# One order of transfers, a finer first half and fp32 rank-16 products in a four-layer chain on one core

## The chip, the core and the metric

The kernel runs on one core of one Trainium2 chip. The metric is the device time of one execution in microseconds (us). The engines are TensorE (PE; its weight loads are shown apart, as PEld), VectorE (DVE), ScalarE (ACT), GpSimd (POOL) and SyncE (SP, which only issues transfers here). Each runs its own instructions in the order in which they are written and waits on semaphores for the others.

## What is computed

The input is x of 32 batches, 32 positions and 128 features, all in fp32. Four layers follow, each added to its input:

```python
x = x + L0(x, zX, zY, zR)           # second differences along positions and features, plus zR*x*(1-x)
x = x + L1(x, subject)              # x @ W[subject].T + b[subject]: one of 8 matrices 128x128 per batch
x = x + L2(x, subject)              # relu(x wi' + rank-16 common + rank-16 expert), then the same with wo; 128 -> 512 -> 128
x = x + L3(x, kind)                 # scores tanh(x W1 + b1) v, one of three masks, softmax, pooled rows / count
```

The common rank-16 terms are folded into wi and wo on the chip (`wi = base + 2 * a'b`). The eight experts' rank-16 factors stand side by side as 128 columns: the product with all of them is taken ("low" on the way in, "mid" on the way out), the columns of other experts are set to zero by a mask `expert`, and the result goes through the second factor.

## The kernel before

**Layout.** Features lie on partitions, tokens (batch, position) on the free axis: 1024 tokens, in two chunks of 512 (c = 0 and 1). One PSUM bank holds 128x512 fp32 values. For L0 and L1 the work goes by parts (`PARTS`, L42): two quarters of 256 tokens and one half of 512.

**Products in three terms.** Outside the small ones, a product of L2 is done as three fp32r matmuls: values and weights are split into a high part (an ACT copy to fp32r) and a low part (a subtraction), and `products` (L655) issues high x high (L652), low weights x high (L653) and, behind a wait for the low part of the values, high weights x low (L660). The names tell the parts: x2h, x2l, wih, wil, a1h, a1l (the experts' first factor in), b1h, b1l (second), a2h, a2l and b2h, b2l (the same on the way out), lowh, lowl, midh, midl, hh, hl (the hidden values after relu).

**Transfers.** SP issues eight loads in the order of L214 to L221: the first half of x, w_subject with an identity, common, w_in, b_in, the second half of x, w_out, pool_in. ACT issues `first` (the z's and the second-difference matrix, L356), POOL issues `ids` (L243).

**L0** (DVE, POOL, PE). POOL computes `grow` and `rest` (L233, L235), DVE `near` (L426, L428), `along` (L434), `across` from PE's second difference (L670, L440), then react, sums and x1 (L447, L450, L453). POOL adds the bias (x1b, L241).

**L1.** The subject's matrix is copied to wb, batch by batch, by ACT (L308) and, for the three batches of HELP, by POOL (L255), at an offset that is read from `words` (L202). `subject(u)` (L679) has x1 of a batch as weights (32 columns) and wb as the moving operand (128 columns), so that y comes out with tokens on rows; ACT copies it out (`copy_y`, L312), PE turns it (`turn_y`, L692, L698), DVE adds it to x1b (`add_x2`, L455, L458), and ACT and DVE split x2 (L317, L464).

**L2.** For the first chunk: `down` (low), `base` (wi), `pick_low` (L466, L470), the split of low (L321, L476), `lora` (L731), then ACT's relu (L325) and DVE's `relu_rest` (L480), `to_mid` and `to_out` (L745, L755), `pick_mid` and its split (L487, L330, L493), `up` (L763), `add_x3` (L499). In between stand L1 of the second half (subject(2), subject(3)) and, after it, the second chunk.

**L3** goes in three steps (`STEPS`, L161): mask, attend, score, softmax, pooled, and the three stores of L225.

The order on each engine is written out by hand: SP L213 to L226, POOL L243 to L300, ACT L356 to L415, DVE L546 to L645, PE L810 to L923. PE begins with eight matmuls on zeros, `keep_warm(WARM)` (L811).

Of the kernel before, what the change touches and what calls it, by code (L numbers as in the profile page):

```python
# [20 lines left out]
GU = G // NU  # L21
# [3 lines left out]
ROWS = 32  # L25
HELP = 3
# [5 lines left out]
def columns(**widths):  # L32
# [9 lines left out]
PARTS = [(0, BU), (BU, BU), (2 * BU, 2 * BU)]  # L42
WARM = 8
IDS, N_IDS = columns(subject=B, mask=G, power=B)
FIRST, N_FIRST = columns(zX=B, zY=B, zR=B, row=1, expert=1, second=D)
SUBJECT, N_SUBJECT = columns(w=E * D, ident=P)
# [6 lines left out]


SEMAPHORES = [
    "d_x0", "d_ids", "d_common", "d_x1", "d_wout", "d_pool", "res_ready", "d_out", "grow_ready", "rest_ready",
    "x1_ready", "x1b_ready", "et_zeroed", "d_first", "centre_ready", "d_win", "a1h_ready", "a1l_ready",
    "bias_ready", "d_bin", "b1h_ready", "b1l_ready", "a2h_ready", "a2l_ready", "type_ready", "pen_part_ready",
    "pen_sum_ready", "pen_ready", "wb_ready", "y_done", "y_ready", "x2_ready", "x2h_ready", "low_ready",
    "lowh_ready", "hid_done", "hh_ready", "attn_done", "attn_ready", "x3n_done", "x3n_ready", "sd_ready",  # L60
    "e_ready", "d_wsub", "warm_ready", "words_ready", "wi_ready", "wih_ready", "wo_ready", "woh_ready",
    "near_ready", "along_ready", "second_done", "across_ready", "react_ready", "sums_ready", "yt_done",
    "x2l_ready", "low_done", "lowl_ready", "hl_ready", "mid_done", "mid_ready", "midh_ready", "midl_ready", "b2h_ready", "b2l_ready", "out_done", "x3_ready",
    "score_done", "smax_ready", "et_ready", "esum_ready", "den_ready", "rden_ready", "pooled_done",
    "zeros_ready", "centre_t_ready", "prod_ready", "hot_ready", "wi_done", "bias_done", "expert_ready", "scaled_ready", "res_first", "wo_common_ready", "wb_helped",
    "wil_ready", "wo_done", "wol_ready", "cnt_part_ready", "cnt_sum_ready", "cnt_ready",
# [3 lines left out]
def program(nc, ids, first, x_t, w_subject, common, w_in, b_in, w_out, pool_in, out):  # L70
    with ExitStack() as ctx:
# [3 lines left out]
        def sem(name):  # L75
# [3 lines left out]
        ids_sb = sb("ids_sb", [P, N_IDS], I32)  # L79
        first_sb = sb("first_sb", [P, N_FIRST])  # L80
        x = sb("x", [P, B, S])
        wsub = sb("wsub", [P, N_SUBJECT])
        com = sb("com", [ROWS, N_COMMON])
# [11 lines left out]
        centre_t = sb("centre_t", [P, B])  # L95
        centre = sb("centre", [P, B])
        near = sb("near", [P, B, S])
        along = sb("along", [P, B, S])
        grow = sb("grow", [P, B, S])
        rest = sb("rest", [P, B, S])  # L100
        react = sb("react", [P, B, S])
        across = sb("across", [P, B, S])
        sums = sb("sums", [P, B, S])
# [4 lines left out]
        hot = sb("hot", [ROWS, B])  # L108
# [4 lines left out]
        y = sb("y", [P, G, D])  # L113
# [5 lines left out]
        a1h, a1l = sb("a1h", [P, E * R], F32R), sb("a1l", [P, E * R], F32R)  # L119
        b1h, b1l = sb("b1h", [P, F], F32R), sb("b1l", [P, F], F32R)  # L120
        wi, wih, wil = sb("wi", [P, F]), sb("wih", [P, F], F32R), sb("wil", [P, F], F32R)
        wo_common = sb("wo_common", [P, K * D])
        wo, woh, wol = sb("wo", [P, K * D]), sb("woh", [P, K * D], F32R), sb("wol", [P, K * D], F32R)
        a2h, a2l = sb("a2h", [P, K * E * R], F32R), sb("a2l", [P, K * E * R], F32R)
        b2h, b2l = sb("b2h", [P, D], F32R), sb("b2l", [P, D], F32R)
# [3 lines left out]
        mid, midh, midl = sb("mid", [P, NC * T]), sb("midh", [P, NC * T], F32R), sb("midl", [P, NC * T], F32R)  # L129
# [23 lines left out]
        PS_DIFF = [bank[0], bank[1], bank[5]]  # L153
        PS_YT = [bank[0], bank[1], bank[0], bank[1]]
        PS_Y = [bank[2], bank[3], bank[3], bank[3]]

        PS_HID = [bank[i] for i in (4, 2, 5, 1, 4, 2, 5, 4)]
        PS_LOW = [bank[6], bank[3]]
        PS_WARM, PS_WI, PS_WO, PS_BIAS = bank[5], bank[4], bank[7], bank[6]

        STEPS = [dict(g0=0, n=GC, out=bank[7], mid=bank[6], attn=bank[0], turn=bank[1], score=bank[3],  # L161
                      pool=[bank[2], bank[5]]),
                 dict(g0=GC, n=GC // 2, out=bank[7], mid=bank[6], attn=bank[0], turn=bank[1], score=bank[5],
                      pool=[bank[0]]),
                 dict(g0=GC + GC // 2, n=GC // 2, out=bank[4], mid=bank[2], attn=bank[3], turn=bank[6], score=bank[7],
# [18 lines left out]
        def batches(u):  # L184
            return slice(BU * u, BU * (u + 1))

        def part(i):
            return slice(PARTS[i][0], PARTS[i][0] + PARTS[i][1])

        def tokens(u):  # L190
            return slice(TU * u, TU * (u + 1))
# [21 lines left out]
        def _(sp):  # L213
            sp.dma_start(x[:, 0:B // 2], by_batch(x_t[:, 0:T])).then_inc(s["d_x0"], 16)  # L214
# [4 lines left out]
            sp.dma_start(x[:, B // 2:B], by_batch(x_t[:, T:2 * T])).then_inc(s["d_x1"], 16)  # L219
# [9 lines left out]
        def _(pool):  # L229
            def rate(i):  # L230

                bs = part(i)
                pool.tensor_tensor(grow[:, bs], x[:, bs], over_batch(zR[:, bs]), ALU.mult).then_inc(s["grow_ready"], 1)  # L233
                pool.wait_ge(s["grow_ready"], i + 1)
                pool.tensor_tensor(rest[:, bs], over_batch(centre[:, bs]), grow[:, bs], ALU.subtract)\  # L235
                    .then_inc(s["rest_ready"], 1)

            def add_bias(i):
                bs = part(i)
# [6 lines left out]
            (word,) = load_words(pool, 1, 2)  # L246
            helped = [(b, place(pool, word, b)) for b in range(2 * BU - HELP, 2 * BU)]
            pool.wait_ge(s["d_first"], 16)
            pool.wait_ge(s["centre_ready"], 1)
            pool.wait_ge(s["d_x0"], 16)  # L250
            rate(0)
            rate(1)
            pool.wait_ge(s["d_wsub"], 16)
            for b, at in helped:
                last = pool.tensor_copy(wb[:, b], wsub[:, bass.ds(at, D)])  # L255
            last.then_inc(s["wb_helped"], 1)
            pool.wait_ge(s["bias_ready"], 1)
            add_bias(0)
            add_bias(1)
            pool.wait_ge(s["d_win"], 16)  # L260
            pool.wait_ge(s["a1h_ready"], 1)
            pool.tensor_tensor(a1l[:], win[:, W_IN["a"]], f32(a1h[:]), ALU.subtract).then_inc(s["a1l_ready"], 1)
            pool.wait_ge(s["wih_ready"], 1)
            for h in range(2):
                cols = slice(F // 2 * h, F // 2 * (h + 1))
                pool.tensor_tensor(wil[:, cols], wi[:, cols], f32(wih[:, cols]), ALU.subtract).then_inc(s["wil_ready"], 1)
# [3 lines left out]
            pool.wait_ge(s["d_x1"], 16)  # L270
            rate(2)
# [3 lines left out]

            pool.wait_ge(s["wo_common_ready"], 1)
            pool.tensor_tensor(wo[:], wo_common[:], wout[:, W_OUT["base"]], ALU.add).then_inc(s["wo_ready"], 1)
            add_bias(2)
# [14 lines left out]
            pool.wait_ge(s["b2h_ready"], 1)  # L293
            pool.tensor_tensor(b2l[:], wout[:, W_OUT["b"]], f32(b2h[:]), ALU.subtract).then_inc(s["b2l_ready"], 1)

# [7 lines left out]
        def _(act):  # L303
            def gather(b0, b1):

                for b in range(b0, b1):
                    at = place(act, loaded[b // WORD], b)
                    act.copy(wb[:, b], wsub[:, bass.ds(at, D)]).then_inc(s["wb_ready"], 1)  # L308

            def copy_y(u):  # L310
                act.wait_ge(s["y_done"], u + 1)
                act.copy(y[:, GU * u:GU * (u + 1)], PS_Y[u][:, 0:TU].rearrange("p (g d) -> p g d", g=GU))\  # L312
                    .then_inc(s["y_ready"], 1)

            def split_x2(u):
                act.wait_ge(s["x2_ready"], u + 1)
                act.copy(x2h[:, tokens(u)], x2[:, tokens(u)]).then_inc(s["x2h_ready"], 1)  # L317

            def split_low(c):
                act.wait_ge(s["low_ready"], c + 1)  # L320
                act.copy(lowh[:, T * c:T * (c + 1)], low[:, T * c:T * (c + 1)]).then_inc(s["lowh_ready"], 1)  # L321
# [35 lines left out]

# [639 lines left out]
```

## Time and profile before

| | us |
|---|---|
| three runs | 59.87, 59.62, 59.71; median 59.71 |
| span of the profiled execution, first to last instruction | 57.4 |
| median less span | 2.3 |
| PE busy | 47.7 (83% of the span) |
| PE weight loads busy | 38.9 (68%) |
| DVE busy | 40.1 (70%) |
| ACT busy | 24.7 (43%) |
| POOL busy | 22.7 (40%) |
| DMA, chain that ended last | 8% of the span |

The profiled execution is known by its span alone, not by a time of its own; the three runs lie 2.2 to 2.5 us above it. Busy time counts an engine's instructions. PE's ends are modelled, so the step from one matmul's start to the next one's says more than the duration. The granted clock is 1.00 for 2.4 GHz and 0.50 for 1.2 GHz.

### The profile page before, as it was taken

Reading aid. Unit: us, or ns where it says so; the run is one execution under the profiler, and the core shown is the slowest. Engines: PE = TensorE matmul, PEld = TensorE weight load, DVE = VectorE, ACT = ScalarE, POOL = GpSimd, SP = SyncE. Lnnn points to the kernel's source line nnn. Section 1 sums busy time; section 2 is a strip of 40 time slices with the busy share of each in tenths; the row PEclk is TensorE's granted clock in tenths of the full one; section 3 lists DMA queues with packets and bytes.
Section 4 is the critical chain, followed back from the end, with each engine's and each line's share of the span. In section 5 each row is a group of like instructions: output and inputs, shape, how many; then the busy total and the mean of one; then the engine's idle time right before and its main releaser. Section 6 shows DMA issues by size and latency. Waiting matters only on the chain.

```text
span 57.4 us, 1023 instructions
## 1 busy us (share of the span) xinstructions
PE 47.7 (83%) x312; PEld 38.9 (68%) x312; DVE 40.1 (70%) x97; ACT 24.7 (43%) x72; POOL 22.7 (40%) x32
## 2 busy tenths in 40 slices
PE   2999780299999999299999999999999999994400
PEld 2998320278688997185668888877899998883300
DVE  1000799999949999999894789508369763579940
ACT  1800039733369439079954035046750142296000
POOL 2900079947939999407998300000000000007300
PEclk9999998555555699999999999999999999999999
DMA  0599997000000000000000000000000000000062
GB/s 0 155 420 321 308 406 305 9 6 0 0 0 0 0 0 11 0 0 0 0 0 0 6 0 0 0 0 0 11 0 0 0 0 0 0 0 0 31 242 92
DMA packets 1668, 3.33 MB, mean 58 GB/s; under 512 B 208, under 2 KB 720, under 8 KB 1664
## 3 DMA queue, kind: packets, MB, share of 16 engines
q1 hardware_dynamic: 1488, 3.13, 15.3%
q10 hardware_dynamic: 144, 0.12, 0.7%
q8 instruction: 2, 0.03, 0.2%
q0 software_dynamic: 32, 0.04, 0.2%
q14 instruction: 2, 0.02, 0.1%
HBM read 2.76 MB, written 0.52 MB: 57 GB/s over the span
## 4 chain that ended last, share of the span: by engine, by line
PE 54%; DVE 28%; DMA 8%; issue 4%; DVEq 1%; ACT 0%; POOLq 0%
PE bank L660 13%; PE bank L652 12%; PE bank L653 12%; DMA ids_sb<-ids 8%; PE bank L688 6%; DVE x2l L464 4%; DVE et L519 3%; DVE lowl L476 3%; PE bank L676 3%; PE bank L698 3%; DVE along L434 2%; DVE near L426 2%; PE bank L789 2%; PE bank L670 1%; DVE sums L450 1%
## 5 line engine op out<-in xcount | busy, mean ns | idle before, releaser
L300 POOL TENSOR_TENSOR res<-scaled,x3n 128x256 f32<-128x256 f32 x2 | 1.4, 722 | 20.0 <-ACT scaled L353 20.0
L308 ACT COPY wb<-wsub 128x128 f32 x29 | 6.6, 300 | 5.7 <-issue 5.7
L480 DVE SCALAR_TENSOR_TENSOR hl<-bank,hh 128x512 fp32r<-128x512 f32 x8 | 5.4, 686 | 2.9 <-ACT hh L325 2.9
L325 ACT ACTIVATE hh<-bank 128x512 fp32r<-128x512 f32 x8 | 4.7, 601 | 5.9 <-PE bank L660 5.8
L688 PE MATMUL bank<-wb,x 128*32 128x128 f32 x64 | 3.5, 349 | 2.8 <-DVE x L453 2.8
L688 PEld LDWEIGHTS bank<-wb,x 128*32 128x32 f32 x64 | 2.0, 134 | 4.4 <-ACT wb L308 4.0
L665 PE MATMUL bank<-zeros 128*128 128x128 f32 x16 | 3.8, 432 | 1.1 <-DVE zeros L546 1.1
L233 POOL TENSOR_TENSOR grow<-x,first_sb 128x256 f32<-128x256 f32 (+1 forms) x3 | 2.6, 860 | 4.6 <-DVE centre L562 4.6
L665 PEld LDWEIGHTS bank<-zeros 128*128 128x128 f32 x16 | 3.5, 331 | 1.1 <-DVE zeros L546 1.1
L652 PE MATMUL bank<-hh,woh 128*128 128x256 f32 (+1 forms) x12 | 4.2, 349 | 0.0
L806 PE MATMUL bank<-x3n,et 128*128 128x128 f32 x16 | 2.9, 295 | 1.4 <-DVE et L519 1.3
L330 ACT CAST midh<-mid 128x256 fp32r<-128x256 f32 (+1 forms) x3 | 1.4, 477 | 6.0 <-DVE mid L487 6.0
L652 PE MATMUL bank<-hh,a2h 128*128 128x256 f32 (+1 forms) x12 | 3.9, 328 | 0.0
L660 PE MATMUL bank<-lowl,b1h 128*128 128x512 f32 x8 | 3.1, 408 | 1.0 <-DVE lowl L476 1.0
L670 PE MATMUL bank<-x,first_sb 128*128 128x256 f32 x8 | 3.9, 616 | 0.0
L653 PE MATMUL bank<-hh,a2l 128*128 128x256 f32 (+1 forms) x12 | 3.8, 320 | 0.0
L660 PE MATMUL bank<-hl,a2h 128*128 128x256 f32 (+1 forms) x12 | 3.8, 320 | 0.0
L660 PE MATMUL bank<-hl,woh 128*128 128x256 f32 (+1 forms) x12 | 3.8, 320 | 0.0
L652 PE MATMUL bank<-x2h,wih 128*128 128x512 f32 (+1 forms) x10 | 3.8, 383 | 0.0
L464 DVE TENSOR_TENSOR x2l<-x,x2h 128x256 fp32r<-128x256 f32 x4 | 3.5, 894 | 0.5 <-ACT x2h L317 0.5
L653 PE MATMUL bank<-hh,wol 128*128 128x256 f32 (+1 forms) x12 | 3.8, 319 | 0.0
L653 PE MATMUL bank<-x2h,wil 128*128 128x512 f32 (+1 forms) x10 | 3.8, 375 | 0.0
(114 smaller groups left out, 135.0 us busy)
## 6 DMA issues: line engine op xcount, KB each, us to landing
wsub<-w_subject SPq DMA_DIRECT2D x1, 576.0 KB, 4.6
wout<-w_out SPq DMA_DIRECT2D x1, 576.0 KB, 7.1
x<-x_t SPq DMA_DIRECT2D x2, 256.0 KB, 4.7
win<-w_in SPq DMA_DIRECT2D x1, 320.0 KB, 5.8
bin_<-b_in SPq DMA_DIRECT2D x1, 256.0 KB, 5.9
out<-res SPq DMA_DIRECT2D x1, 256.0 KB, 2.0
out<-res SPq DMA_DIRECT2D x2, 128.0 KB, 1.8
com<-common SPq DMA_DIRECT2D x1, 176.0 KB, 5.1
```

Source lines behind the costliest of these rows:

```text
L233: pool.tensor_tensor(grow[:, bs], x[:, bs], over_batch(zR[:, bs]), ALU.mult).then_inc(s["grow_ready"], 1)
L308: act.copy(wb[:, b], wsub[:, bass.ds(at, D)]).then_inc(s["wb_ready"], 1)
L325: act.activation(hh[:, c, k], PS_HID[K * c + k][:], ACT.Relu).then_inc(s["hh_ready"], 1)
L464: dve.tensor_tensor(x2l[:, ts], x2[:, ts], f32(x2h[:, ts]), ALU.subtract).then_inc(s["x2l_ready"], 1)
L480: dve.scalar_tensor_tensor(out=hl[:, c, k], in0=PS_HID[K * c + k][:], scalar=0.0, in1=f32(hh[:, c, k]), op0=ALU.max, op1=ALU.subtract).the ...
L652: pe.matmul(o, wh, vh, start=start, stop=False)
L653: pe.matmul(o, wl, vh, start=False, stop=False)
L660: return [pe.matmul(o, wh, vl, start=False, stop=stop) for o, wh, wl, vh, vl, start, stop in which]
L665: pe.matmul(PS_WARM[:, 0:P], zeros[:, 0:P], zeros[:, 0:P], start=True, stop=True)
L670: return pe.matmul(PS_DIFF[i][:, TU * h:TU * (h + 1)], first_sb[:, FIRST["second"]], x[:, b0:b0 + BU], start=True, stop=True)
L688: last = pe.matmul(PS_Y[u][S * q:S * (q + 1), D * g:D * (g + 1)], x1[:, b], wb[:, b], start=True, stop=True)
L806: pe.matmul(pooled_rows(step, i), et[:, g].rearrange("p q l -> p (q l)"), x3n[:, g], start=True, stop=True).then_inc(s["pooled_done"], 1)
```

## The change

In order of the engines:

- **SP and the other queues.** x comes in three pieces: the first quarter, then the second-difference matrix alone, then the second quarter; the second half comes with the identity, after b_in. `first` on ACT's queue holds the z's and all ids. POOL issues nothing. `common` has 16 rows instead of 32.
- **L0.** DVE does the first quarter to its end before it touches the second. The 1 of `centre` moves into react, a scalar_tensor_tensor.
- **L1 of the first half.** wb of the batch is the weights (128 columns) and x1 the moving operand (32 columns), so that y comes out with features on rows: no copy, no turning. add_x2 writes x2h and x2 from the same PSUM operand, both on DVE. L1 of the second half keeps its form, in one piece of 16 batches, and now follows to_out(0, 0).
- **L2.** `down` and `up` are one fp32 matmul each in place of three fp32r ones; the splits of a1, b2 and mid go. The rest of the first chunk goes by quarters (`high_products`, `low_products`, `lora` of 256 columns, by blocks). wi is summed and split in two halves, wo is summed by DVE alone.
- **Keep-warm matmuls.** 3, 4 and 1 more on zeros.
- **PSUM banks** are dealt out anew.

```diff
-PARTS = [(0, BU), (BU, BU), (2 * BU, 2 * BU)]
+PARTS = [(0, 2), (2, 2), (4, 4)]
+HELPED = (5, 6, 7)
 SP
-            sp.dma_start(x[:, 0:B // 2], by_batch(x_t[:, 0:T])).then_inc(s["d_x0"], 16)
+            sp.dma_start(x[0], by_batch(x_t[:, 0:TU])).then_inc(s["d_x0"], 16)
+            sp.dma_start(second_sb[:], second).then_inc(s["d_second"], 16)
+            sp.dma_start(x[1], by_batch(x_t[:, TU:2 * TU])).then_inc(s["d_x1"], 16)
...
-            sp.dma_start(x[:, B // 2:B], by_batch(x_t[:, T:2 * T])).then_inc(s["d_x1"], 16)
+            sp.dma_start(late_sb[:], late).then_inc(s["d_late"], 16)
 POOL
-            pool.dma_start(ids_sb[:], ids).then_inc(s["d_ids"], 16)
+            pool.wait_ge(s["d_x0"], 16)
+            grow_by_rate(0)
+            pool.wait_ge(s["centre_ready"], 1)
+            subtract_growth(0)
+            (word,) = load_words(pool, 0, 1)
+            helped = [(b, place(pool, word, b)) for b in HELPED]
+            gather(*helped)
+            grow_by_rate(1)
             add_bias(0)
+            subtract_growth(1)
+            split_wi(0)
+            split_wi(1)
             add_bias(1)
-            pool.tensor_tensor(a1l[:], win[:, W_IN["a"]], f32(a1h[:]), ALU.subtract).then_inc(s["a1l_ready"], 1)
             pool.tensor_tensor(b1l[:], bin_[:], f32(b1h[:]), ALU.subtract).then_inc(s["b1l_ready"], 1)
+            grow_by_rate(2)
+            subtract_growth(2)
             pool.tensor_tensor(a2l[:], wout[:, W_OUT["a"]], f32(a2h[:]), ALU.subtract).then_inc(s["a2l_ready"], 1)
-            pool.tensor_tensor(wo[:], wo_common[:], wout[:, W_OUT["base"]], ALU.add).then_inc(s["wo_ready"], 1)
             pool.tensor_tensor(wol[:], wo[:], f32(woh[:]), ALU.subtract).then_inc(s["wol_ready"], 1)
+            add_bias(2)
 ACT
+            word = {0: load_words(act, 0, 1)[0]}
+            gather(0, 8)
+            word[1] = load_words(act, 1, 2)[0]
+            gather(8, 11)
+            split_wi(0)
+            split_wi(1)
+            gather(11, 16)
+            word[2] = load_words(act, 2, 3)[0]
             act.copy(b1h[:], bin_[:]).then_inc(s["b1h_ready"], 1)
+            split_low(0)
+            gather(16, 20)
             act.copy(a2h[:], wout[:, W_OUT["a"]]).then_inc(s["a2h_ready"], 1)
-            act.activation(wo_common[:], PS_WO[:], ACT.Copy, scale=ALPHA).then_inc(s["wo_common_ready"], 1)
+            split_low(1)
+            gather(20, 24)
+            word[3] = load_words(act, 3, 4)[0]
             relu(0, 0)
+            gather(24, 28)
             relu(0, 1)
             act.copy(woh[:], wo[:]).then_inc(s["woh_ready"], 1)
+            relu(0, 2)
+            gather(28, 32)
             relu(0, 3)
+            copy_rows()
             split_x2(2)
-            split_mid(0)
 DVE
+            dve.wait_ge(s["d_x0"], 16)
+            neighbours(0)
+            scale_neighbours(0)
+            scale_second(0)
+            add_up(0)
+            react_and_add(0)
+            neighbours(1)
+            scale_neighbours(1)
             dve.tensor_copy(bias[:], PS_BIAS[:, 0:B]).then_inc(s["bias_ready"], 1)
+            scale_second(1)
+            sum_wi(0)
+            sum_wi(1)
+            add_x2(0)
+            add_up(1)
+            split_x2(0)
+            react_and_add(1)
+            pick_low(0)
+            neighbours(2)
+            scale_neighbours(2)
+            split_low(0)
             add_x2(1)
             split_x2(1)
             scale_second(2)
+            pick_low(1)
+            add_up(2)
+            sum_wo()
+            split_low(1)
+            react_and_add(2)
 PE
+                    last = pe.matmul(PS_Y[i][:, S * n:S * (n + 1)], wb[:, b], x1[:, b], start=True, stop=True)
...
+                pe.matmul(PS_LOW[c][:, cols], win[:, W_IN["a"]], x2[:, tokens(i)], start=True, stop=True)\
+                    .then_inc(s["low_done"], 1)
...
+                pe.matmul(STEPS[n]["out"][:, 0:P * STEPS[n]["n"]], wout[:, W_OUT["b"]], mid[:, step_tokens(STEPS[n])],
+                          start=False, stop=True).then_inc(s["out_done"], 1)
...
             keep_warm(WARM)
+            second_difference(0)
+            keep_warm(3)
+            second_difference(1)
+            keep_warm(4)
             pe.matmul(PS_BIAS[:, 0:B], com[:, COMMON["bias"]], hot[:], start=True, stop=True)\
             pe.matmul(PS_WI[:], com[:, COMMON["wi_a"]], com[:, COMMON["wi_b"]], start=True, stop=True)\
+            subject(0, 0, BU).then_inc(s["y_done"], 1)
+            common_out(0)
+            common_out(1)
+            keep_warm(1)
+            high_products(0)
+            down(0)
+            low_products(0)
+            common_out(2)
+            common_out(3).then_inc(s["wo_done"], 1)
+            subject(1, BU, 2 * BU).then_inc(s["y_done"], 1)
+            second_difference(2)
+            high_products(1)
+            down(1)
+            low_products(1)
+            lora(0, 0, 1, 2, 3)
+            lora(1, 0, 1)
+            lora(1, 2)
+            lora(1, 3)
             to_mid(0, 0)
             to_mid(0, 1)
-            turn_y(2)
-            subject(3)
             to_out(0, 0)
+            subject_rows(GC, G).then_inc(s["rows_done"], 1)
             to_out(0, 1)
             to_mid(0, 2)
+            turn_rows()
             to_out(0, 2)
             to_mid(0, 3)
-            x2_products(2, 4, down(2, 4))[0].then_inc(s["low_done"], 1)
+            down(2)
             to_out(0, 3)
```

In the cut above the waits are mostly left out, as are lines that keep their place. Of them matter: wol and woh are both waited for ahead of to_out(0, 0), b1h and b1l ahead of lora, and `high_products` waits for each half of wih and wil.

## Rows read from the trace of the kernel before

**Rows 1.** The chain that ended last, in order of time: start, us, what

```profile
1.26 4.75 DMA ids_sb<-ids
...
22.41 1.78 DVE lowl L476
...
49.43 0.42 DVE x L499
```

**Rows 2.** Windows: busy PE, PEld, DVE, ACT, POOL; clock, DMA share, GB/s

```profile
30.00:49.40 19.40, 19.40 (x132) 17.03 (x132) 12.13 (x30) 6.78 (x15) 1.86 (x3) 1.00 0.00 1
```

**Rows 3.** Windows of half a us, same columns

```profile
9.50:10.00 0.50, 0.00 (x0) 0.00 (x0) 0.50 (x2) 0.50 (x4) 0.42 (x2) 0.53 0.49 176
...
19.50:20.00 0.50, 0.50 (x4) 0.45 (x4) 0.50 (x2) 0.00 (x0) 0.43 (x1) 0.72 0.00 0
...
23.50:24.00 0.50, 0.00 (x0) 0.00 (x0) 0.50 (x1) 0.00 (x0) 0.13 (x1) 1.00 0.00 0
```

**Rows 4.** Timeline of PE to 12.5 us: start, us, engine, line, what [idle before]

```profile
1.06 3.78 PE L665 MATMUL bank<-zeros 128*128 128x128 f32 x16 [1.06 <-DVE zeros L546]
4.63 1.77 PE L670 MATMUL bank<-x,first_sb 128*128 128x256 f32 x4
6.98 0.30 PEld L676 LDWEIGHTS bank<-com 32*128 32x128 f32 x2
7.31 1.02 PE L822 MATMUL bank<-com 32*128 32x512 f32 x2
11.17 1.08 PE L688 MATMUL bank<-wb,x 128*32 128x128 f32 x16 [2.84 <-DVE x L453]
```

**Rows 5.** Timeline, DVE and POOL from 9.5 to 13.3 us

```profile
10.23 1.38 POOL L255 COPY wb<-wsub 128x128 f32 x3
10.60 0.42 DVE L453 TENSOR_TENSOR x<-sums,react 128x256 f32<-128x256 f32 x1
11.58 0.61 POOL L241 TENSOR_TENSOR x1b<-x,bias 128x256 f32<-128x256 f32 x1
11.71 0.76 DVE L447 TENSOR_TENSOR react<-rest,x 128x256 f32<-128x256 f32 x1
12.84 0.43 DVE L453 TENSOR_TENSOR x<-sums,react 128x256 f32<-128x256 f32 x1
```

**Rows 6.** Timeline, DVE and POOL from 16.7 to 24.8 us

```profile
16.78 0.42 DVE L458 TENSOR_TENSOR x<-bank,x1b 128x256 f32<-128x256 f32 x1 [0.85 <-PE bank L698]
17.02 1.28 POOL L269 TENSOR_TENSOR b1l<-bin_,b1h 128x512 fp32r<-128x512 f32 x1 [0.87 <-ACT b1h L371]
17.12 2.66 DVE L464 TENSOR_TENSOR x2l<-x,x2h 128x256 fp32r<-128x256 f32 x2
18.26 1.23 POOL L233 TENSOR_TENSOR grow<-x,first_sb 128x512 f32<-128x512 f32 x1
19.57 1.11 POOL L235 TENSOR_TENSOR rest<-centre,grow 128x512 f32<-128x512 f32 x1
24.10 0.68 DVE L447 TENSOR_TENSOR react<-rest,x 128x512 f32<-128x512 f32 x1
```

**Rows 7.** What ACT's sequencer does on the line that loads `words`: duration ns

```profile
L202 ACTq TENSOR_LOAD <-words x1: 515/515/515, 6.5 to 6.5; - x1
```

**Rows 8.** Timeline, ACT and PE from 24 to 36.5 us

```profile
24.77 1.09 ACT L325 ACTIVATE hh<-bank 128x512 fp32r<-128x512 f32 x2 [1.70 <-PE bank L660]
27.39 0.92 ACT L308 COPY wb<-wsub 128x128 f32 x4
28.67 0.65 PE L688 MATMUL bank<-wb,x 128*32 128x128 f32 x16
29.25 0.50 PE L652 MATMUL bank<-hh,woh 128*128 128x512 f32 x1
35.74 0.39 PE L652 MATMUL bank<-midh,b2h 128*128 128x512 f32 x1
36.42 0.39 PE L652 MATMUL bank<-x2h,wih 128*128 128x512 f32 x1
```

More of the change, by code:

```diff
@@ L67, with program @@
+    "et_zeroed", "et_ready", "esum_ready", "den_ready", "rden_ready", "pooled_done", "scaled_ready", "res_first",
+    "res_ready",
 ]
[L70 removed]
+def program(nc, first, x_t, second, late, w_subject, common, w_in, b_in, w_out, pool_in, out):
     with ExitStack() as ctx:
@@ L94, in program @@
         zeros = sb("zeros", [P, P])
-        centre_t = sb("centre_t", [P, B])
         centre = sb("centre", [P, B])
[L97 to L103, printed above, removed]
+        near, along, across, grow, rest, react, sums = (
+            sb(n, [P, B, S]) for n in ("near", "along", "across", "grow", "rest", "react", "sums"))
         x1 = sb("x1", [P, B, S])
@@ L182, in f32, with groups, batches, tokens @@
             return ap.bitcast(F32)
-        def batches(u):
-            return slice(BU * u, BU * (u + 1))
-        def part(i):
+        def groups(i):
             return slice(PARTS[i][0], PARTS[i][0] + PARTS[i][1])
-        def tokens(u):
-            return slice(TU * u, TU * (u + 1))
+        def batches(i):
+            return slice(Q * PARTS[i][0], Q * (PARTS[i][0] + PARTS[i][1]))
+        def tokens(i):
+            return slice(P * PARTS[i][0], P * (PARTS[i][0] + PARTS[i][1]))
+        def here(i):
+            c = PARTS[i][0] // GC
+            return c, slice(P * (PARTS[i][0] - GC * c), P * (PARTS[i][0] - GC * c + PARTS[i][1]))
+        def copied(b):
+            return sum(n not in HELPED for n in range(b + 1)), sum(n in HELPED for n in range(b + 1))
         def tiles(step):
@@ new lines, in pick_low, with sum_wo @@
+            def pick_low(i):
+                c, cols = here(i)
+                dve.wait_ge(s["low_done"], i + 1)
+                dve.tensor_tensor(by_batch(low[:, tokens(i)]), by_batch(PS_LOW[c][:, cols]), over_batch(expert[:, batches(i)]),
+                                  ALU.mult).then_inc(s["low_ready"], 1)
+            def sum_wo():
+                dve.wait_ge(s["wo_done"], 1)
+                dve.wait_ge(s["d_wout"], 16)
+                dve.scalar_tensor_tensor(out=wo[:], in0=PS_WO[:], scalar=ALPHA, in1=wout[:, W_OUT["base"]], op0=ALU.mult,
+                                         op1=ALU.add).then_inc(s["wo_ready"], 1)
@@ new lines, in base, with x2_products, high_products @@
+            def base(i, k):
+                c, cols = here(i)
+                ks, ts = slice(P * k, P * (k + 1)), tokens(i)
+                return PS_HID[K * c + k][:, cols], wih[:, ks], wil[:, ks], x2h[:, ts], x2l[:, ts], cols.start == 0, False
+            def x2_products(i, *ks):
+                pe.wait_ge(s["x2h_ready"], i + 1)
+                products(*[base(i, k) for k in ks], vl_ready=(s["x2l_ready"], i + 1))
+            def high_products(i):
+                pe.wait_ge(s["x2h_ready"], i + 1)
+                for k in range(K):
+                    o, wh, _, vh, _, start, _ = base(i, k)
+                    pe.wait_ge(s["wih_ready"], k // 2 + 1)
+                    if PS_HID[k] is PS_Y[i]:
+                        pe.wait_ge(s["x2_ready"], i + 1)
+                    pe.matmul(o, wh, vh, start=start, stop=False)
+                for k in range(K):
+                    o, _, wl, vh, _, _, _ = base(i, k)
+                    pe.wait_ge(s["wil_ready"], k // 2 + 1)
+                    pe.matmul(o, wl, vh, start=False, stop=False)
@@ L726, in bank_of, with low_products @@
+            def low_products(i):
+                pe.wait_ge(s["x2l_ready"], i + 1)
+                for k in range(K):
+                    o, wh, _, _, vl, _, _ = base(i, k)
+                    pe.matmul(o, wh, vl, start=False, stop=False)
             def bank_of(c, k):
```

448 lines of the change are left out of this document (177 added, 271 removed).

## The prediction

> **What bounds the kernel now.** I read the chain that ended last first, then the windows, then the timelines engine by engine. The chain begins with the wait for the ids, 4.75 us of transfer [rows 1], goes through DVE until the low part of `low` is written at 22.41 to 24.19 [rows 1], and from there through PE to the last x3, which DVE starts at 49.43 [rows 1]. The windows say what kind of stretch that last one is: from 30 to 49.4 us PE is busy in all of the 19.40 us, at a granted clock of 1.00 [rows 2]. So everything from to_out(0, 0), which begins at 29.25 [rows 8], to 49.43 is 20.2 us of PE work without a hole. A change ahead of it is worth what it moves the start of that block, less the work that it puts into it.
>
> Ahead of it two things cost time. PE stands still for 2.84 us before L1's first matmul at 11.17 [rows 4]; the granted clock falls to half in the window from 9.5 to 10, and comes back only in the one from 19.5 to 20 [rows 3]. And DVE and POOL hold each other up. x2l of two quarters takes DVE 2.66 us while POOL runs b1l and grow [rows 6]; alone, a two-operand DVE instruction of 256 columns takes 0.42, as x1 does [rows 5]. The starts and ends fit taking turns: react starts at 11.71 under x1b, which ends at 12.19, and ends 0.28 later, at 12.47 [rows 5]; x2l's first waits for b1l's end at 18.30, grow then waits for it, its second waits for grow's end at 19.49 and ends 0.29 later [rows 6]. DVE instructions with an operand in PSUM are not in the turns: this and not their number is what decides below.
>
> **Step 1, front to x1 of the first quarter: earlier.** DVE no longer waits for ids (landed 6.01 [rows 1]) and starts at the landing of 128 KB of x; I put it at 4.0 (bounds 3.5 and 4.4, since PE's second difference, which waits for twice the bytes and for `first`, began near 4.6 [rows 4]). Ten instructions at 0.42 or less, two of them behind POOL's grow and rest at 0.6 each [rows 5], end at 8.2. Before, it was 11.02 [rows 5]: 2.8 us earlier.
>
> **Step 2, PE's front takes part of it back.** The eight keep-warm matmuls end at 4.84 [rows 4]. After them come the difference (0.9, half of 1.77), three keep-warms (6 x 0.236 = 1.4 at the rate of L665's sixteen in 3.78, half of it at the high clock: I take 1.0), the second difference (0.45), four more (0.9), bias and wi (0.2 and 0.9, L822's two in 1.02 [rows 4]): 9.2. L1 in its new form has a 128-column weight load in front of each 32-column matmul, twice per batch in fp32. Nothing before has that shape; two such loads with a short matmul take 0.30 overlapping, and the next pair starts 0.22 after the first [rows 4], so 0.11 per load, 1.76 us for eight batches. The lower bound is the old form, 1.08 at half clock [rows 4] or 0.65 [rows 8]. I take 1.76: the load has 128 columns now and not 32. y of the first quarter is there at 11.0. Removed against this are copy_y and turn_y. DVE, with near, along, bias, expert, across and the two halves of wi in between, is at add_x2(0) at 10.9: the two meet.
>
> **Step 3, to x1 of the second quarter: no earlier.** From 11.0 DVE has two add_x2 (0.35 each by step), add_up(1), x2l, react and x1 (0.42 each), and two of these fall behind the two halves of wil (0.6 to 0.7 each, priced as x1b [rows 5]): 13.8. Before it was 13.27 [rows 5]. Doing the first quarter to its end costs the second its place. The gain of step 1 is spent.
>
> **Step 4, DVE from 13.8.** The order is pick_low(0), neighbours(2) and its edges, scale_neighbours(2), split_low(0), add_x2(1). POOL has x1b, b1l, grow(2), rest(2), a2l ready at the same time, so turns are taken: near waits for x1b (to 14.5) and ends at 15.0; b1l 1.28, then the edges, 16.3; grow(2) 0.9 (its 1.23 less the 0.3 in which it waited [rows 6]), then along, 17.8; rest(2) 0.9, then low's split, 19.0. add_x2(1) writes x2h at 19.4. Before, the add of the second quarter started at 16.78 [rows 6]. a2l then holds x2l(1) to 20.5; across(2), pick_low(1), add_up(2), sum_wo (0.6 or 0.35 each) and the last split follow: lowl(1) is written at 23.2. PE meanwhile: subject(1) and the half's difference end at 16.9, then it has nothing until 19.4. high(1), down(1), low(1), lora(0) and the first terms of lora(1) are 8 x 0.11 + 0.44 + 0.44 + 12 x 0.11 + 4 x 0.11 = 3.5, to 23.0, at the high clock. The first hidden bank is done at 23.6. ACT too is there at 23.6, after three loads of a word (0.515 [rows 7] and its arithmetic, 0.75).
>
> Here a rule speaks as well. POOL's three copies ran from 10.23 to 11.61, and x1 took 0.42 inside that time [rows 5], so I charge copies nothing. By the Trainium skill (SBUF — State Buffer, Who interferes with whom) a DVE instruction with two SBUF inputs is blocked by any GpSimd instruction that reads SBUF, and "the other **fully blocks**"; copies read it too. By that rule near(1) and along(1) would wait for the helpers' copies, and the sum would be 0.5 us higher.
>
> **Step 5, to_out(0, 0).** It waits for wol: relu 0.6, four gathers 0.9, relu 0.6 [rows 8], the copy woh 0.6, wol on POOL 1.3 (as b1l [rows 6]): 27.7. PE waits here some 1.2 us in all. Before: 29.25 [rows 8]. 1.5 us earlier.
>
> **Step 6, what now stands in the block.** L1 of the second half (two times 0.65 [rows 8], 1.3 with its start) and one more turning of two groups (0.2) come in. down(2) and up(0) are fp32 of 512 columns: 0.88 (the 1.77 of L670 is 512 columns at half rate; upper bound L822's 1.02 [rows 4]) for 0.68, the three terms' step from 35.74 to 36.42 [rows 8]: 0.4 for both; up(1) and up(2) of 256: 0.15 for both. Together 2.0. The splits that go (a1, b2, mid) were covered by PE's work, so they give nothing there; they would show only if PE waited for them, and it waits nowhere from 30 us on [rows 2]. Last, the tail after x3 has the same instructions.
>
> **Sum.** -1.5 + 2.0 = +0.5 on the span of 57.4: 57.9. The profile knows only its span; the median of the runs lies 2.3 above it: **60.2 us**. A measurement of this kernel can tell about 0.5% from no change, 0.3 us; the own range of this case is 59.3 to 61.0, since the chain of steps 3 to 5 has twenty waits of 0.05 and the ends of step 2 in it.
>
> **Rival 1, the clock falls (slower).** PE idles from 16.9 to 19.4 in my sum, close to the 2.84 us in which it fell before [rows 3, 4] and more than the hole at 23.5, over which it stayed at 1.00 [rows 3]. The 3.5 us of step 4 would be up to 7; with some of it hidden and the clock back in time, +1.3: 61.5, and 63 or more if it stays low as before or falls already under the thin subject matmuls. It decides from a hole of about 2 us on. For it: steps 2 to 4. Against it: eight new keep-warms. Chance 0.27.
>
> **Rival 2, the turns don't form (faster).** If DVE is not held from 13.8 on, because POOL is late with b1l or its instructions leave DVE room, x2h(1) comes at 16.5, PE goes through without a hole (16.9 + 3.5 = 20.4), the first hidden bank is done 3 us earlier, at 20.7, and so is wol: 57.2. Half of that gives 58.7. It decides in favour of the change once lowl(1) is written before 22.5. For it: POOL loses a1l and the addition for wo. Against it: every pair in rows 5 and 6. Chance 0.33.
>
> **Rival 3, no use at the front.** The transfers are the same bytes less 88 KB of padding, and PE, not DVE, sets y of the first quarter (step 2): with x landing at 4.4 nothing moves. That is inside the forecast.
>
> **Chances.** The forecast 0.40 (of it 0.04 faster, 0.14 the same, 0.22 slower), rival 1 0.27 (all slower), rival 2 0.33 (0.31 faster, 0.02 the same). Faster 0.35, the same 0.16, slower 0.49. The range takes in the middle of rival 2 and most of rival 1: 57.2 to 62.3.
>
> **What would show it.** Step 1: x1's first at about 8.2. Step 2: y's sixteen matmuls of the first quarter in 1.8 us. Step 3: x1's second at 13.8 or later. Step 4: DVE durations of near, along and split_low above 0.7 with POOL beside them, PE idle 2 us or more before high_products(1), and the clock there. Step 5: wol as the last wait of to_out(0, 0), near 27.7. Step 6: no hole from there to the last x3. I'm wrong if to_out(0, 0) starts before 26 or PE runs at half clock after 19.

## The result and the profile after

| | median us | runs | ratio to the kernel before |
|---|---|---|---|
| before, beside it | 59.79 | 59.62 to 60.27 (4) | |
| changed | 62.48 | 64.05, 62.06, 62.02, 62.90 | 1.041 [1.032, 1.050] |

The change makes the kernel slower by 4.1%. The ratio leaves the longest run out, in which PE's clock was low for longest; that run is the profiled one, so its span of 62.2 us is about 2 us more than those of the two runs at 62.0 (60.2).

The page of the changed kernel, span and granted clock by slices of 1.55 us, and under it three of its half-us windows (columns as in [rows 2]):

```profile
span 62.2 us, 1056 instructions
PEclk9999999555555555999999999999999999999999
```

```profile
11.00:11.50 0.50, 0.50 (x3) 0.46 (x3) 0.35 (x2) 0.50 (x3) 0.50 (x2) 0.62 0.06 19
16.50:17.00 0.50, 0.50 (x3) 0.50 (x4) 0.50 (x2) 0.50 (x4) 0.50 (x1) 0.50 0.00 0
24.50:25.00 0.50, 0.50 (x4) 0.44 (x3) 0.00 (x0) 0.00 (x0) 0.00 (x0) 0.73 0.00 0
```

The clock falls between 11.0 and 11.5 and comes back after 24.5, some 13 us later; before, it was low from 9.5 to 19.5 [rows 3]. There is no hole around the fall: PE is busy in all of the window, and has been since 7.86. The chain of waits of the changed kernel, start, us, what:

```profile
2.58 5.23 DMA com<-common
...
9.21 1.90 PE bank L682 x16
...
12.94 0.85 PE bank L730 x4
...
14.65 0.85 PE bank L708 x2
...
17.50 3.55 PE bank L682 x16
21.05 1.87 PE bank L666 x2
```

Against [rows 1] DVE is gone from the chain between 8 and 25 us. One quarter of L1 takes 1.90 us at the high clock and 3.55 at the low one; the old form took 1.08 at the low one [rows 4]. x1 of the second quarter is ready on DVE at 13.44, but PE comes to its L1 only at 17.50, since the first quarter's products, from 12.94 on, run at the low clock too; that L1 and the half's second difference then take 5.4 us together, and high_products(1) waits for them on PE. The timeline of PE and DVE in the same profile:

```profile
6.60 0.43 DVE L443 TENSOR_TENSOR x<-sums,react 128x256 f32<-128x256 f32 x1
...
7.86 0.40 PE L838 MATMUL bank<-hot,com 16*128 16x32 f32 x2 [0.81 <-DMA com<-common]
...
11.15 0.42 DVE L450 TENSOR_TENSOR x2h<-bank,x1b 128x256 fp32r<-128x256 f32 x1 [1.15 <-PE bank L682]
...
13.01 0.43 DVE L443 TENSOR_TENSOR x<-sums,react 128x256 f32<-128x256 f32 x1
...
21.09 0.42 DVE L450 TENSOR_TENSOR x2h<-bank,x1b 128x256 fp32r<-128x256 f32 x1 [1.12 <-PE bank L682]
...
21.93 1.84 PE L730 MATMUL bank<-x2h,wih 128*128 128x256 f32 x4
...
31.58 0.47 PE L650 MATMUL bank<-hh,woh 128*128 128x512 f32 x1 [0.69 <-issue]
...
54.26 0.42 DVE L500 TENSOR_TENSOR x<-bank,x 128x256 f32<-128x256 f32 x1 [1.91 <-PE bank L784]
```

to_out(0, 0) starts at 31.58, 2.3 us later than in [rows 8]; from there to the last x3 it is 22.7 us, against 20.2 in [rows 1, 8]. That leaves two questions: where the 4 to 5 us ahead of the block were lost, and whether they are always lost.

### The profile page after: what moved, and what is told of

It reads as the page before. It is cut to its first block, busy times and chain, and to the rows that moved or that the text cites. A ratio compares the mean times of both kernels' runs of the same rounds, so it can differ in the third digit from the quotient of the medians.

```text
span 62.2 us, 1056 instructions
## 1 busy us (share of the span) xinstructions
PE 54.9 (88%) x334; PEld 45.3 (73%) x334; DVE 36.2 (58%) x97; ACT 20.9 (34%) x62; POOL 18.8 (30%) x28
## 4 chain that ended last, share of the span: by engine, by line
PE 64%; DVE 15%; DMA 8%; issue 3%; SPq 3%; DVEq 1%; ACT 0%
PE bank L658 10%; PE bank L650 9%; PE bank L682 9%; DMA com<-common 8%; PE bank L651 8%; PE bank L708 4%; PE bank L671 4%; PE bank L666 3%; DVE et L520 3%; PE bank L784 3%; PE bank L734 3%; PE bank L730 3%; DVE hl L486 2%; PE bank L691 2%; PE bank L806 2%
## 5 line engine op out<-in xcount | busy, mean ns | idle before, releaser
L663 PE MATMUL bank<-zeros 128*128 128x128 f32 x32 | 6.3, 359 | 1.1 <-DVE zeros L547 1.1
L663 PEld LDWEIGHTS bank<-zeros 128*128 128x128 f32 x32 | 5.8, 265 | 1.4 <-DVE zeros L547 1.0
L328 ACT CAST lowh<-low 128x256 fp32r<-128x256 f32 (+1 forms) x3 | 1.4, 479 | 14.1 <-DVE low L470 14.1
L682 PEld LDWEIGHTS bank<-x,wb 128*128 128x128 f32 x32 | 5.3, 261 | 1.0 <-issue 1.0
L682 PE MATMUL bank<-x,wb 128*128 128x32 f32 x32 | 5.6, 340 | 0.0
L452 DVE TENSOR_TENSOR x<-bank,x1b 128x256 f32<-128x256 f32 (+1 forms) x3 | 1.5, 506 | 4.2 <-PE bank L698 4.2
L650 PE MATMUL bank<-lowh,b1h 128*128 128x256 f32 (+1 forms) x12 | 3.7, 326 | 0.0
L470 DVE TENSOR_TENSOR low<-bank,expert 128x256 f32<-128x256 f32 (+1 forms) x3 | 1.5, 510 | 3.8 <-PE bank L708 3.8
L651 PE MATMUL bank<-lowh,b1l 128*128 128x256 f32 (+1 forms) x12 | 3.7, 319 | 0.0
L658 PEld LDWEIGHTS bank<-hl,a2h 128*128 128x128 f32 x12 | 2.3, 188 | 1.8 <-DVE hl L486 1.7
```

The source lines that it names most:

```text
L650: pe.matmul(o, wh, vh, start=start, stop=False)
L651: pe.matmul(o, wl, vh, start=False, stop=False)
L658: return [pe.matmul(o, wh, vl, start=False, stop=stop) for o, wh, wl, vh, vl, start, stop in which]
L663: pe.matmul(PS_WARM[:, 0:P], zeros[:, 0:P], zeros[:, 0:P], start=True, stop=True)
L682: last = pe.matmul(PS_Y[i][:, S * n:S * (n + 1)], wb[:, b], x1[:, b], start=True, stop=True)
```

## The experiments

Theory 1: the clock decides, and the new form of L1 makes a low clock dear (3.5 us per quarter). Theory 2: DVE and POOL taking turns holds the second quarter (step 4). Theory 3, formed on the way: the thin matmuls of the new form, not holes, take the clock down.

**The changed kernel again** (`a_same`, no edit).

> The changed kernel again, for a second profile and for the spread. [...] Theory 2 (DVE and POOL take turns, step 4 of the prediction): DVE is the one that PE waits for between 17 and 23 us, whatever the clock.

Measured: 59.38, 62.84, 61.09, 62.00, before 59.97. The run at 59.38 is the profiled one. Its page and its timeline:

```profile
span 57.6 us, 1056 instructions
PEclk9999999999999999999999999999999999999998
```

```profile
9.09 1.97 PE L682 MATMUL bank<-x,wb 128*128 128x32 f32 x16
...
14.54 1.97 PE L682 MATMUL bank<-x,wb 128*128 128x32 f32 x16
16.35 1.10 PE L666 MATMUL bank<-late_sb,second_sb 128*128 128x512 f32 x2
18.87 0.73 PE L730 MATMUL bank<-x2h,wih 128*128 128x256 f32 x4 [1.41 <-DVE x2h L450]
...
26.89 0.48 PE L650 MATMUL bank<-hh,woh 128*128 128x512 f32 x1 [0.69 <-issue]
```

```profile
7.13 0.42 DVE L443 TENSOR_TENSOR x<-sums,react 128x256 f32<-128x256 f32 x1
7.24 1.12 POOL L244 COPY wb<-wsub 128x128 f32 x3 [2.04 <-DMA wsub<-w_subject]
7.47 0.49 DVE L413 TENSOR_TENSOR near<-x_sb 128x240 f32<-128x240 f32 x1
...
12.96 0.43 DVE L443 TENSOR_TENSOR x<-sums,react 128x256 f32<-128x256 f32 x1
...
14.52 1.27 DVE L415 TENSOR_SCALAR near<-late_sb 128x32 f32<-128x32 f32 x1
15.82 1.47 DVE L421 TENSOR_TENSOR along<-near,first_sb 128x512 f32<-128x512 f32 x1
17.21 1.26 DVE L482 TENSOR_TENSOR lowl<-low,lowh 128x256 fp32r<-128x256 f32 x1
18.40 0.41 DVE L450 TENSOR_TENSOR x2h<-bank,x1b 128x256 fp32r<-128x256 f32 x1
...
22.09 0.42 DVE L482 TENSOR_TENSOR lowl<-low,lowh 128x256 fp32r<-128x256 f32 x1
...
25.52 1.28 POOL L284 TENSOR_TENSOR wol<-wo,woh 128x512 fp32r<-128x512 f32 x1 [5.90 <-ACT woh L383]
...
49.58 0.42 DVE L500 TENSOR_TENSOR x<-bank,x 128x256 f32<-128x256 f32 x1 [1.91 <-PE bank L784]
```

Here the clock holds throughout, and the same program takes 57.6 us where the other profile has 62.2. In this profile, and not in the other, DVE is what PE waits for (1.41 us ahead of high_products(1)), and its three instructions of step 4 take 1.27, 1.47 and 1.26 us beside POOL where 0.2 to 0.7 would do. Up to 11 us the starts on PE and DVE differ between the two profiles by 0.9 us at most, and L1 begins at 9.09 and 9.14. From there on high_products(1) starts 3.1 us earlier where the clock holds (18.87 for 21.93), to_out(0, 0) 4.7 us (26.89 for 31.58), and the block behind it takes 22.7 us in both. So the difference between 59.4 and 64 is the clock; theory 2 holds where the clock does. The mean clocks of the first set fit: 0.927 over 60.2 us is 2 x 0.073 x 60.2 = 8.8 us at half clock for the runs at 62.0, 11.9 us for the one at 62.9, 13.7 for the one at 64.05; and 0.3 us for 59.38. A mean clock does not say where the low stretch lies: in the profile of `a_roles` below, 2.3 of its 5.7 us fall into the last 3 us of the span, where PE has no work.

**The form of L1, both ways.** In the changed kernel with the old operand roles (`a_roles`), and in the kernel before with the new ones (`b_drows`):

```diff
 a_roles
-                    last = pe.matmul(PS_Y[i][:, S * n:S * (n + 1)], wb[:, b], x1[:, b], start=True, stop=True)
+                    g, q = n // Q, n % Q
+                    last = pe.matmul(PS_Y[i][S * q:S * (q + 1), D * g:D * (g + 1)], x1[:, b], wb[:, b],
+                                     start=True, stop=True)
 b_drows
+                if u < 2:
+                    for n in range(BU):
+                        last = pe.matmul(PS_Y[u][:, S * n:S * (n + 1)], wb[:, BU * u + n], x1[:, BU * u + n],
+                                         start=True, stop=True)
...
-            turn_y(0)
-            turn_y(1)
-            copy_y(0)
-            copy_y(1)
```

> The changed kernel with L1 of the first half in the old operand roles (x1 as 32-column weights, wb moving), without a copy or a turning behind it: that layer's values for the first half are therefore not those of the reference. Theory 1: one quarter of L1 took 3.46 us at half clock in the new form and should take about 1.1 in the old one, so x2 of the second quarter comes 2.4 us earlier, and the run takes 59.3 to 60.3 us. Theory 2: DVE is held by POOL's instructions anyway, so the run stays above 61.

> The kernel before with one part of the change alone: L1 of the first half with wb as weights, y read from PSUM without copy or turning. Theory 1: at half clock two quarters cost PE 3.5 us each for 1.1 and 0.35 of turning, about 4 us more in all, of which DVE's own work hides one or two: 61 to 62.5 us. If the form is not the cost: 59.0 to 59.8, since a copy and a turning go.

Measured: a_roles 60.82 (60.41 to 61.31), ratio 1.014 [1.008, 1.020]; b_drows 62.56 (62.21 to 62.71), ratio 1.042 [1.037, 1.046], before 59.97. The timeline of b_drows:

```profile
11.46 3.60 PE L691 MATMUL bank<-x,wb 128*128 128x32 f32 x16 [1.97 <-DVE x L451]
14.99 1.65 PE L678 MATMUL bank<-com 32*128 32x128 f32 x6
16.56 3.62 PE L691 MATMUL bank<-x,wb 128*128 128x32 f32 x16
```

The new form alone, put into the kernel before, costs 2.6 us, as much as the whole change: two quarters at 3.6 us each. Taking the copy and the turning out did not pay for it. Its clock was low for longer, too: from 7.5, ahead of L1, to 24.5 in its profile, and by the mean clocks for 16 to 19 us against 7 to 12 in the kernel before beside it. How much the form would cost at the high clock, no run tells. a_roles came back to 0.5 us above what theory 1 expects and below what theory 2 does: both have a part. In its profile the clock holds at 11 us and falls at 18.7 instead, behind 2.90 us in which PE waited for x2h:

```profile
18.32 0.94 PE L732 MATMUL bank<-x2h,wih 128*128 128x256 f32 x4 [2.90 <-DVE x2h L450]
```

**More matmuls on zeros in the kernel before** (`b_warm`).

```diff
+            keep_warm(13)
             subject(0)
```

> The kernel before with 13 more matmuls on zeros in the 2.84 us in which PE stands still ahead of L1. If idle time is what took the clock down at 9.6 us, it stays at 1.00 and the stretch from 11.2 to 19.8 is shorter on PE; DVE and POOL then bound it (theory 2), so the gain is 0.5 to 2 us: 57.7 to 59.2. If the clock falls all the same, 59.7 to 60.2.

Measured: 61.25, 61.27, 59.77 and 59.94, median 60.60; ratio 0.997 [0.992, 1.002], which rests on the last two. No gain. From the timeline of its profile, the run at 61.25:

```profile
9.16 5.81 PE L665 MATMUL bank<-zeros 128*128 128x128 f32 x26
14.90 0.64 PE L688 MATMUL bank<-wb,x 128*32 128x128 f32 x16
```

The clock fell at 7.9, before the added matmuls, and came back at 14.7. At the low clock these took 5.81 us and held L1 back to 14.90, where it had started at 11.17 [rows 4]. So this run does not show what idle time ahead of L1 does to the clock; it shows that zeros in front of work that is ready are work too.

**More matmuls on zeros in the changed kernel** (`a_held1`, `a_held2`), and with another DVE order (`a_order`).

```diff
 a_held1
-            keep_warm(4)
+            keep_warm(8)
...
-            keep_warm(1)
+            keep_warm(3)
             high_products(0)
...
             second_difference(2)
+            keep_warm_beside(9)
             high_products(1)
 a_held2, further
                     last = pe.matmul(PS_Y[i][:, S * n:S * (n + 1)], wb[:, b], x1[:, b], start=True, stop=True)
+                    if n % 2 == 0:
+                        (keep_warm_beside if i else keep_warm)(1)
 a_order: a_held2 with keep_warm_beside(3), and on DVE
             neighbours(2)
-            scale_neighbours(2)
             split_low(0)
             add_x2(1)
             split_x2(1)
+            scale_neighbours(2)
             scale_second(2)
```

> The changed kernel with 15 more matmuls on zeros where PE has nothing to do: 4 more ahead of the bias, 2 more ahead of high_products(0), 9 ahead of high_products(1). Theory 1 (the clock decides between 59.4 and 62 to 64 us, and idle time takes it down): the clock stays at 1.00 in nearly every run, 59.2 to 59.9, spread under 0.6. Theory 3 (the 32-column matmuls of L1's new form, not idle time, take it down): the clock still falls near 11 us in most runs, median over 61.

> As a_held1, and one matmul on zeros after every second batch inside L1 of both quarters. Theory 3: now the clock holds, at the price of 0.9 us in the front: 59.8 to 60.6, spread under 0.6. Theory 1: same as a_held1 plus 0.3 to 0.9.

> As a_held2 (3 zero matmuls ahead of high_products(1) instead of 9), with scale_neighbours(2) on DVE moved behind the second quarter's add and split. Theory 2 says that, once the clock holds, DVE's turns with POOL set x2h of the second quarter (18.4 us in the profile of the changed kernel that held its clock): one turn of rest(2) and one of along, 1.5 to 2 us, go from ahead of it, so 58.3 to 59.2, and 1 us or more under a_held2. If the turns don't bind, it equals a_held2.

Measured, before 60.02: a_held1 64.35 (63.21 to 64.83), ratio 1.082 [1.075, 1.089]; a_held2 63.31 (62.64 to 65.47), 1.057 [1.049, 1.066]; a_order 62.93 (61.32 to 64.20), 1.033 [1.026, 1.041]. a_held1 lies above 61, as theory 3 has it, though its clock falls at 14.1 and not near 11; the times expected of a_held2 and a_order missed. Where their clocks held, a_order took 61.3 to 61.8 and a_held2 62.6 to 63.3, and the six zero matmuls fewer are worth as much (0.59 us on PE for 1.93): the order on DVE gave nothing there. Two windows of a_held1:

```profile
1.10:14.00 12.90, 12.90 (x73) 11.56 (x74) 7.21 (x24) 5.67 (x18) 6.04 (x11) 1.00 0.64 208
```

```profile
14.00:14.50 0.50, 0.50 (x5) 0.50 (x4) 0.40 (x3) 0.11 (x1) 0.00 (x0) 0.61 0.00 0
```

By its records, whose ends are modelled, PE is busy in all 12.90 us up to 14, and the clock falls all the same. So no hole that a trace shows is needed for a fall (theory 1's cause is out), and filling holes is no remedy here. The zeros are not free either: y of the first quarter is taken up at 12.62 instead of 11.10 us. In a_held2 four of the seven runs kept a mean clock of 0.995 to 1.00, and took 62.6 to 63.3: with the clock held, the zeros cost what the clock had.

**The rank-16 products alone** (`b_fp32`): down and up as one fp32 matmul in the kernel before, the splits of a1, b2 and mid left out.

```diff
-                return PS_LOW[TU * u0 // T][:, cols], a1h[:], a1l[:], x2h[:, ts], x2l[:, ts], True, True
+                pe.wait_ge(s["x2_ready"], u1)
+                return pe.matmul(PS_LOW[TU * u0 // T][:, cols], win[:, W_IN["a"]], x2[:, ts], start=True, stop=True)
...
-                (last,) = products((STEPS[n]["out"][:, 0:P * STEPS[n]["n"]], b2h[:], b2l[:], midh[:, ts], midl[:, ts],
+                pe.matmul(STEPS[n]["out"][:, 0:P * STEPS[n]["n"]], wout[:, W_OUT["b"]], mid[:, ts],
```

> The kernel before with one part of the change alone: down and up as one fp32 matmul each, the splits of a1, b2 and mid gone. Step 6 of the prediction puts 0.55 us on PE for down(2) and the three up and nothing back in the block; ahead of it down of the first half is at half clock, where fp32 costs 0.3 more, and the split of a1 goes from ACT and POOL (0.3 and 0.5, beside other work): 60.2 to 60.9 against 59.97, not under 59.9.

Measured: 59.82 (59.47 to 60.66; 12 runs) beside 60.02 (59.08 to 60.42; 17 runs), ratio 1.006 [1.001, 1.011]. The expectation, 60.2 to 60.9 and not under 59.9, missed. The medians of all runs and the ratio differ in sign; by the interval it is a cost of 0.7 us at most. Two things cancel: the span is longer (median 58.0 for 57.8), and what the runs take beyond their span is 1.8 us, for 2.2 in the kernel before. What that part is, no trace shows. This part of the change is nearly neutral.

**The DVE order, the second difference, the old L1, and all three.** Without zeros added: the order of a_order alone (`a_ord1`); with it second_difference(2) ahead of high_products(0) in place of keep_warm(1) (`a_diff`); the changed kernel with the old L1 in full, copy and turning included (`a_rows`); and all of it (`a_rowsbest`).

```diff
 a_diff, a_rowsbest
-            keep_warm(1)
+            second_difference(2)
             high_products(0)
 a_rows, a_rowsbest
+            def copy_first(i):
+                act.wait_ge(s["ya_done"], i + 1)
+                act.copy(ya[:, groups(i)], PS_Y[i][:, 0:TU].rearrange("p (g d) -> p g d", d=D)).then_inc(s["ya_ready"], 1)
...
+            def turn_first(i):
+                for g in range(2):
+                    last = pe.transpose(PS_Y[i][:, TU + P * g:TU + P * (g + 1)], ya[:, 2 * i + g], ident)
+                last.then_inc(s["y_done"], 1)
```

> The changed kernel with scale_neighbours(2) on DVE moved behind the second quarter's add and split, and nothing else. Where the clock holds, x2h of the second quarter comes about 1.3 us earlier than 18.4 and the run takes 58.0 to 58.6; where it falls near 11 us PE sets the pace and the move gives nothing: 61.5 to 63. Two groups of runs, as the clock of each run says. If DVE's turns never bound, the held runs take 59.4.

> As a_ord1, with the half's second difference (512 columns of fp32) moved from between L1 and high_products of the second quarter to ahead of high_products(0), in place of the one matmul on zeros: it fills time in which PE waits for x2h and adds no work. If the thin matmuls of L1 and the 16-row ones, one after another, are what takes the clock down, more runs hold it; where it falls, 1.7 us of it are off the path all the same: 60 to 61.5, and 58.0 to 59.0 where it holds.

> The changed kernel with L1 of the first half put back to the old form, complete with ACT's copy and PE's turning. Theory 3 (the new form is what costs: 1.86 us of PE per quarter for 0.65, and 3.5 for 1.1 at half clock, and it takes the clock down by itself): 58.6 to 60.0 with no run over 61. If the clock falls for another reason, there are runs at 61 or more.

> a_rows with the DVE order of a_ord1 and the second difference moved as in a_diff: what the theories together point to. 57.6 to 58.8, under both kernels; if the turns on DVE and the form of L1 are not the two costs, it stays at 59.4 or more.

| before 59.88 | median us | all runs | ratio |
|---|---|---|---|
| a_ord1 | 60.19 | 59.71 to 61.37 (12) | 1.004 [1.000, 1.009] |
| a_diff | 60.32 | 59.26 to 63.48 (12) | 0.996 [0.991, 1.000] |
| a_rows | 61.25 | 61.16 to 62.46 (6) | 1.023 [1.018, 1.028] |
| a_rowsbest | 59.56 | 58.91 to 60.33 (6) | 0.985 [0.977, 0.992] |

a_rows refutes theory 3 as I had put it: L1 of the first half has no 32-column matmuls any more, and all six runs are above 61. Its timeline and windows:

```profile
18.83 0.41 DVE L457 TENSOR_TENSOR x2h<-bank,x1b 128x256 fp32r<-128x256 f32 x1
19.29 0.74 PE L746 MATMUL bank<-x2h,wih 128*128 128x256 f32 x4 [3.02 <-DVE x2h L457]
```

```profile
17.50:18.00 0.50, 0.00 (x0) 0.00 (x0) 0.50 (x2) 0.00 (x0) 0.50 (x1) 1.00 0.00 0
...
20.50:21.00 0.50, 0.50 (x4) 0.41 (x2) 0.42 (x1) 0.00 (x0) 0.00 (x0) 0.50 0.00 0
```

The clock holds at 11 us, and then PE, done early, waits 3.02 us for DVE's turns with POOL; the clock falls at 20.4, 1.1 us behind that hole. It is the first rival of the prediction at the very place that was forecast, only in another kernel. So each half of the change sets up the other's loss: with the slow form of L1 PE is late and half clocked, with the fast one it waits.

In a_ord1 and a_diff the runs at the full mean clock (0.996 to 1.00) took 59.85 and 59.26 to 59.73, not 58.0 to 59.0. Their medians, 60.2 and 60.3, are under the 62.5 and 61.5 of the changed kernel, and by the mean clocks their runs were at half clock for 4.4 and 5.5 us (medians), against 8.8 in the eight runs of the changed kernel. That kernel did not run beside them, its second set ran on another chip, so whether the edits shortened the low stretch stays open. The move of scale_neighbours(2) brings x2h of the second quarter forward but not what follows. In the timeline of a_rowsbest, which has the old L1 as well:

```profile
16.54 0.41 DVE L457 TENSOR_TENSOR x2h<-bank,x1b 128x256 fp32r<-128x256 f32 x1
...
17.73 1.53 DVE L428 TENSOR_TENSOR along<-near,first_sb 128x512 f32<-128x512 f32 x1
...
21.47 0.41 DVE L489 TENSOR_TENSOR lowl<-low,lowh 128x256 fp32r<-128x256 f32 x1
```

```profile
26.60 0.48 PE L657 MATMUL bank<-hh,woh 128*128 128x512 f32 x1 [0.69 <-issue]
```

x2h comes at 16.54 for 18.40 in a_same, but `along` still waits for a turn, only later, and lowl, on which the first hidden bank waits, is written 0.6 us earlier (21.47 for 22.09). By this profile, what an in-order engine has to do up to the instruction that counts bounds it, not the order within. The expectation of 57.6 to 58.8 missed. Still, a_rowsbest is the one version under the kernel before: 1.5% by the ratio, which rests on its three runs at 58.9 to 59.1; by the medians of all runs it is 0.5%. The ratio of a_diff rests on five runs at 59.3 to 59.7 in the same way; by the medians it is 0.7% slower.

## Where the prediction was right and where it missed

**Slower was forecast, the size was not.** 60.2 us against 62.48. The median lies 0.2 us above the stated range; the ratio times the earlier median of the kernel before, 1.041 x 59.71 = 62.2, lies 0.1 inside it. The step that failed is step 4. It has PE done with subject(1) and the half's difference at 16.9, and then prices PE's last 3.5 us "at the high clock". In the profile of the changed kernel all of PE's work from 11.1 to 24.7 us ran at half clock, the difference ended at 22.9, and the hole of 2.5 us that the forecast is built on did not exist. The low clock had its place, its price and 0.27 in rival 1, but the forecast left it out.

- **Step 1** (x1 of the first quarter at 8.2): 7.03 in the profile of the changed kernel, 7.55 in a_same. Earlier than forecast, and worth nothing, as step 2 said.
- **Step 2** (0.11 per load, y at 11.0): sixteen matmuls in 1.90 to 1.97, x2h started at 11.15. Right at the high clock. I gave the form no price at the low one, where it is 3.55 per quarter; that is 1.6 us of step 4's miss.
- **Step 3** (13.8): 13.44, before 13.27. Right: the second quarter gains nothing.
- **Step 4** (turns; x2h at 19.4, a hole of 2.5 us, lowl at 23.2): in a_same 18.40, 1.41 and 22.09 to 22.51, with the three DVE instructions at 1.26 to 1.47. The mechanism is there where the clock holds. In the profiled run it is not what binds: x2h is at 21.09, behind L1 on PE.
- **Step 5** (to_out at 27.7, wol last): 26.89 in a_same, right behind wol, which POOL ends at 26.80; 31.58 in the profiled run.
- **Step 6** (2.0 us more in the block): 22.7 for 20.2, so 2.5, in both profiles alike. One wait of 0.21 us for hl is in it; what the other 0.3 is, no run takes apart.
- **The sum** (span 57.9): 57.6 in a_same, the price of a run that holds its clock, and that was one run in eight of the changed kernel. The agreement is in part luck: to_out came 2.4 us earlier for 1.5, the block grew by 2.5 for 2.0. The 2.3 us from span to median, taken from the kernel before, is 1.8 to 1.9 in all eight runs, so that even this run is at 59.38 and not at 60.2.
- **Rival 1** was priced for a hole between 17 and 19. In the changed kernel the clock fell at 11.1 with PE busy. "63 or more if it stays low as before or falls already under the thin subject matmuls" comes near in place and size (62.0 to 64.05; one run of these four is above 63), with too small a chance.
- **Rival 2** (no turns, 57.2) didn't occur in any profile.
- **The rule on SBUF's shared port** (the Trainium skill, SBUF — State Buffer, Who interferes with whom): the turns between two-operand instructions are there in both profiles of the changed kernel. For POOL's copies a_same tells more than [rows 5]: near of the second quarter ran inside them and took 0.49 us, 0.40 in the other profile, where it ran ahead of them; the three copies took 1.12 for 0.77. There is contention, but the copies bore most of it, and near lost 0.1 us, not the length of a copy.

**What stays open.** What makes the clock fall near 11 us in one profile of the changed kernel and not in the other. Most of its other runs have mean clocks as low, but where their low stretch lies is not on record. PE stood still for 0.81 us ahead of 7.86, waiting for common, in the profile that fell, and not in the one that held; one profile of each shows no cause. A hole is not needed (a_held1), the form of L1 is not needed for a fall later (a_rows), and zeros between thin matmuls help in some runs only (a_held2).

## What to carry to other kernels

Price every PE stage at both clocks before judging a change, and multiply by its own work: a form with more PE time per result (here 1.9 us for 0.65 per quarter) doubles its penalty when the clock is low (3.55 for 1.08), and here the copy and the turning that it saves didn't pay for it (b_drows). Where the state of the clock differs from run to run, one profile may show either kernel: compare per run, by clock and time. Bringing the first piece forward on an in-order engine is worth only what the last piece that the long block waits for gains: here x1 of the first quarter came some 3.5 to 4 us earlier, x1 of the second quarter not at all. Where the clock held, the block began 2.4 us earlier, but the block had grown by 2.5, 1.0 of it by the L1 moved into it.

## What the hardware showed that I had not expected

- The clock fell with PE busy by its records in all of the 12.90 us before (a_held1), and stayed low from 11.1 to 24.7 us in the profile of the changed kernel, though PE was busy in every window of that stretch.
- The same program took 59.38 or 64.05 us, with the clock as the one difference that the two profiles show; the kernel before, low for 10 us in its profile, spreads over 1.2 us in 23 runs (59.25 to 60.48).
- Thirteen more fp32 matmuls on zeros ahead of L1 did not hold the clock (b_warm): it had fallen before them, and they took 5.81 us at half clock.
